# Router logits of a mixture-of-experts kernel from unnormalised rows and a centred gate weight

## The edit

TensorE turns the rows of x as they were loaded, not normalised ones, and multiplies them tile by tile (128 tokens stationary, 8 gate columns moving) with a gate weight from which the mean over its rows has been subtracted; so the logits come out with tokens on partitions, short of the factor 1/sqrt(variance + eps) of their row. That factor is positive, so the top two are picked without it; GpSimd multiplies it in ahead of the exponential. The inverse root is taken on GpSimd by a power, and ScalarE writes the normalised rows, eight tiles before the exponential and eight after it; both halves of the first expert's weights are then split. In the first part the attention weights are loaded earlier, and x is copied to the sum's buffer from SBUF. The token numbers are multiplied into the lane one-hots on VectorE and no longer into the slot one-hots on GpSimd. VectorE writes the indices of the first two gathers directly. `spin` uses another table.

```diff
 class Norm:
-    def variances(self, v, chain, first, count): ...
-    def inverses(self, v, chain, first, count): ...
-    def rows(self, v, first, count, normed): ...
+    def aggregate(self, v, first, count):
         for t in range(first, first + count):
-            last = v.bn_aggr(self.moments[:, t, :], self.stats[:, t, :])
+            v.bn_aggr(self.moments[:, t, :], self.stats[:, t, :]).then_inc(self.has_moments, 1)
+
+    def inverses(self, pool, chain):
...
+        pool.wait_ge(self.has_moments, T)
+        chain(pool.tensor_scalar(variance, self.moments[:, :, 1], 1.0, EPS, ALU.mult, ALU.add))
+        chain(pool.tensor_tensor(inverse, variance, self.minus_half[:], ALU.pow))
...
+        chain(pool.tensor_tensor(scratch, mean, inverse, ALU.mult))
+        pool.tensor_scalar(self.offset[:], scratch, -1.0, 0.0, ALU.mult, ALU.add).then_inc(self.has_offset, 1)
+
+    def rows(self, act, first, count, normed):
+        act.wait_ge(self.has_offset, 1)
         for t in range(first, first + count):
-            v.tensor_scalar(self.xn[:, t, :], self.x[:, t, :], self.moments[:, t, 0:1], self.inverse[:, t:t + 1],
-                            ALU.subtract, ALU.mult).then_inc(normed, 1)
+            act.activation(self.xn[:, t, :], self.x[:, t, :], ACT.Identity, bias=self.offset[:, t:t + 1],
+                           scale=self.inverse[:, t:t + 1]).then_inc(normed, 1)
...
 def spin(pe, const, bank, count):
-        pe.matmul(bank[:, 0:2 * P], const.ones[:], const.pick[:].rearrange("p a c -> p (a c)"), start=True, stop=True)
+        pe.matmul(bank[:, 0:2 * P], const.ones, const.ones_wide[:], start=True, stop=True)
...
         def _(pool):
+            norm.inverses(pool, Chain(pool, pool_chained))
+            pool.wait_ge(norm.has_offset, 1)
+            pool.wait_ge(below_ready, 1)
+            pool.tensor_tensor(exp_in[:], below[:], norm.inverse[:].unsqueeze(2).broadcast_to([P, T, E]),
+                               ALU.mult).then_inc(exp_asked, 1)
...
-                pool.tensor_tensor(tokens_of[:, part], of_tile[:, part],
-                                   token[:, part].unsqueeze(2).broadcast_to([P, PART, LC]), ALU.mult).then_inc(tokens_ready, 1)
...
-            gather(0, 0)
-            gather(1, 1)
+            for e in range(2):
+                pool.wait_ge(rows_listed, e + 1)
+                pool.sem_inc(staged, 1)
+                fetch(e)
...
         def _(act):
             for n in range(DK * BATCH):
-                act.wait_ge(xn_turned, n + 1)
-                act.activation(xn_t[:, k, g * SEQ:(g + 1) * SEQ], ps_h[:, n // 2 % 2, n % 2, :], ACT.Copy).then_inc(xn_t_ready, 1)
-            act.wait_ge(logits_t_made, 1)
-            act.activation(logits_t[:], ps_o[:, 0, :], ACT.Copy).then_inc(logits_t_kept, 1)
+                act.wait_ge(turned, n + 1)
+                act.activation(x_t[:, k, g * SEQ:(g + 1) * SEQ], ps_h[:, n // 2 % 2, n % 2, :], ACT.Copy).then_inc(x_t_ready, 1)
+            for c in range(2):
+                norm.rows(act, c * CHUNK, CHUNK, normed[c])
             act.wait_ge(exp_asked, 1)
             act.activation(exp_out[:], exp_in[:], ACT.Exp).then_inc(exp_done, 1)
+            for c in range(2, T // CHUNK):
+                norm.rows(act, c * CHUNK, CHUNK, normed[c])
+            split_w1(0, 0)
+            split_w2(0, 0)
...
         def _(v):
+                v.tensor_tensor(const.gate[:], wg[:], ps_o[:, 0, 0:E].unsqueeze(1).broadcast_to([P, DK, E]),
+                                ALU.subtract).then_inc(gate_centred, 1)
...
-                v.tensor_scalar(of_lane[:, n, :], const.lane[:], in_tile[:, n:n + 1], None, ALU.is_equal).then_inc(lane_ready, 1)
+                v.tensor_scalar(of_lane[:, n, :], const.lane[:], in_tile[:, n:n + 1], token[:, n:n + 1], ALU.is_equal,
+                                ALU.mult).then_inc(lane_ready, 1)
...
         def _(pe):
             def group_logits(g):
-                for k in range(DK):
-                    last = pe.matmul(ps_o[32 * g:32 * g + 32, 0, :], wg[:, k, :], xn_t[:, k, g * SEQ:(g + 1) * SEQ],
-                                     start=(k == 0), stop=(k == DK - 1), skip_group_check=True)
+                pe.wait_ge(x_t_ready, DK * (g + 1))
+                for t in range(g * CHUNK, (g + 1) * CHUNK):
+                    for k in range(DK):
+                        last = pe.matmul(ps_o[:, 1, t * E:(t + 1) * E], x_t[:, k, t * P:(t + 1) * P], const.gate[:, k, :],
+                                         start=(k == 0), stop=(k == DK - 1))
...
-            spin(pe, const, ps_x[:, 1, :], 10 if first_phase else 24)
+            pe.wait_ge(const.turn_ready, 3)
+            spin(pe, const, ps_x[:, 1, :], 16 if first_phase else 10)
             for g in range(BATCH):
-                if first_phase and g == 1:
-                    spin(pe, const, ps_x[:, 1, :], 10)
-                pe.wait_ge(normed[g], CHUNK)
+                if first_phase:
+                    pe.wait_ge(x_loaded[g], 16)
...
+                if first_phase and g == 1:
+                    pe.wait_ge(wg_loaded, 16)
+                    for k in range(DK):
+                        last = pe.matmul(ps_o[:, 0, 0:E], const.mean_of[:], wg[:, k, :], start=(k == 0), stop=(k == DK - 1))
+                    last.then_inc(gate_mean, 1)
+                    pe.wait_ge(gate_centred, 1)
                 if g > 0:
                     group_logits(g - 1)
-            group_logits(BATCH - 1).then_inc(logits_t_made, 1)
-            pe.wait_ge(logits_t_kept, 1)
-            for j in range(SEQ // P):
-                last = pe.transpose(ps_o[:, 1, j * P:(j + 1) * P], logits_t[:, j * P:(j + 1) * P], const.identity[:])
-            last.then_inc(logits_made, 1)
+            group_logits(BATCH - 1).then_inc(logits_made, 1)
```

More of the change, by code:

```diff
@@ L60, in __init__ @@
         self.earlier = sb("earlier", [P, P], BF16)
-        self.ones = sb("ones", [P, P], BF16)
+        self.ones_wide = sb("ones_wide", [P, 2 * P], BF16)
+        self.ones = self.ones_wide[:, 0:P]
+        self.mean_of = sb("mean_of", [P, P])
+        self.gate = sb("gate", [P, DK, E])
         self.lane = sb("lane", [P, P], F16)
@@ L72, in __init__ @@
         self.filled = enter(nc.semaphore("filled"))
+        self.turn_ready = enter(nc.semaphore("turn_table_ready"))
         self.ready = enter(nc.semaphore("tables_ready"))
     def fill(self, pool):
-        for table, value in ((self.identity, 0.0), (self.identity_bf, 0.0), (self.earlier, 1.0), (self.ones, 1.0),
-                             (self.not_first, 1.0), (self.pick, 0.0), (self.hide_half, 0.0), (self.hide_half_t, 0.0)):
+        pool.memset(self.ones_wide[:], 1.0).then_inc(self.turn_ready, 1)
+        pool.memset(self.identity[:], 0.0).then_inc(self.filled, 1)
+        pool.wait_ge(self.filled, 1)
+        pool.affine_select(self.identity[:], self.identity[:], [[-1, P]], ALU.not_equal, 1.0, base=0,
+                           channel_multiplier=1).then_inc(self.turn_ready, 1)
+        pool.memset(self.mean_of[:], 1.0 / D).then_inc(self.turn_ready, 1)
+        for table, value in ((self.identity_bf, 0.0), (self.earlier, 1.0), (self.not_first, 1.0), (self.pick, 0.0),
+                             (self.hide_half, 0.0), (self.hide_half_t, 0.0)):
             pool.memset(table[:], value).then_inc(self.filled, 1)
@@ L85, in fill @@
         pool.iota(self.token1[:], [[0, K], [P, T]], base=1, channel_multiplier=1, **small).then_inc(self.filled, 1)
[L87 to L90, removed]
+        pool.wait_ge(self.filled, 12)
+        pool.affine_select(self.identity_bf[:], self.identity_bf[:], [[-1, P]], ALU.not_equal, 1.0, base=0,
+                           channel_multiplier=1).then_inc(self.filled, 1)
         pool.affine_select(self.earlier[:], self.earlier[:], [[1, P]], ALU.is_gt, 0.0, base=0,
@@ L99, in fill @@
             rows = slice(half * HALF_ROWS, (half + 1) * HALF_ROWS)
-            pool.wait_ge(self.filled, 17 + 6 * half)
+            pool.wait_ge(self.filled, 15 + 6 * half)
             for part in range(2):
@@ L109, in fill @@
                                    base=-at, channel_multiplier=-1).then_inc(self.filled, 1)
-        pool.wait_ge(self.filled, 29)
+        pool.wait_ge(self.filled, 27)
         pool.sem_inc(self.ready, 1)
@@ L118, in __init__ @@
         self.x, self.xn = x, xn
-        self.rounds, self.roots = 0, 0
         self.stats = stats
@@ L122, in __init__ @@
         self.variance = enter(nc.sbuf_tensor(f"{tag}_variance", [P, T], F32))
-        self.root = enter(nc.sbuf_tensor(f"{tag}_root", [P, T], F32))
+        self.minus_half = enter(nc.sbuf_tensor(f"{tag}_minus_half", [P, T], F32))
         self.inverse = enter(nc.sbuf_tensor(f"{tag}_inverse", [P, T], F32))
         self.scratch = enter(nc.sbuf_tensor(f"{tag}_scratch", [P, T], F32))
-        self.has_variance = enter_semaphore(nc.semaphore(f"{tag}_has_variance"))
-        self.has_root = enter_semaphore(nc.semaphore(f"{tag}_has_root"))
```

(140 more changed lines are left out.)

5 lines of the change are left out of this document (removed).

## The computation

```python
def _layernorm(x, axis=-1, eps=1e-05):
    m = jnp.mean(x, axis=axis, keepdims=True)
    v = jnp.var(x, axis=axis, keepdims=True)
    return (x - m) / jnp.sqrt(v + eps)

def _moe_forward(x, Wg, w1, w2):               # S = 2048 rows, d = 256, E = 8, K = 2, d_ff = 1024
    xr = x.reshape(S, d)
    probs = jax.nn.softmax(xr @ Wg, axis=-1)
    gate_vals, expert_idx = jax.lax.top_k(probs, K)
    ...                                        # the first C = 640 rows of each expert are kept
    dispatched = xr[dispatch_mask.reshape(-1) % S].reshape(E, C, d)
    h = jax.nn.relu(jnp.einsum('ecd,edf->ecf', dispatched, w1))
    expert_out = jnp.einsum('ecf,efd->ecd', h, w2)
    ...                                        # weighted by gate_vals, summed over the two choices

x = x + 0.5 * _L0_ffn_ref(_layernorm(x), L0_ffn_Wg, L0_ffn_w1, L0_ffn_w2)
x = x + _L0_attn_ref(_layernorm(x), L0_attn_w_qkv, L0_attn_w_o)
x = x + 0.5 * _L0_ffn_ref(_layernorm(x), L0_ffn_Wg, L0_ffn_w1, L0_ffn_w2)
```

## Where the time went without the edit

| what | value |
|---|---|
| time, median of 3 runs | 858.06 us (857.02 to 858.62) |
| profiled execution, its own time | 857.71 us |
| its span in the trace | 856.0 us |
| PE busy | 766.5 us (90%) |
| DVE busy | 445.2 us (52%) |
| ACT busy | 370.0 us (43%) |
| POOL busy | 310.7 us (36%) |
| mean granted clock of TensorE | 0.966 |

### One profiled run, no edit

The page is one execution under the profiler, slowest core; times in us unless marked ns, Lnnn a source line. Parts: engine busy times, 40 slices in busy tenths (PEclk is TensorE's granted clock), DMA queues, the critical chain, the costliest instruction groups (busy, mean ns, idle before and its releaser), DMA issues. The chain is left out here.

```text
span 856.0 us, 15881 instructions
## 1 busy us (share of the span) xinstructions
PE 766.5 (90%) x6126; PEld 669.7 (78%) x6126; DVE 445.2 (52%) x848; ACT 370.0 (43%) x611; POOL 310.7 (36%) x363
## 2 busy tenths in 40 slices
PE   5789999999999988878788887866799999999997
PEld 3469999999999975555555554444699999999997
DVE  7755444634553037566666576256554446345530
ACT  4215445534553111555554556423154455345531
POOL 3164454455413361141321122201644544554133
PEclk9999999999999996989999999898999999999999
DMA  9434554254322242221022010052345543543222
GB/s 331 115 98 114 140 139 114 60 150 128 93 55 26 26 160 88 77 77 73 7 77 101 21 59 28 20 179 53 95 111 144 139 111 65 150 127 92 58 25 25
DMA packets 60070, 80.27 MB, mean 94 GB/s; under 512 B 11140, under 2 KB 46980, under 8 KB 59988
## 3 DMA queue, kind: packets, MB, share of 16 engines
q1 hardware_dynamic: 44660, 60.35, 21.0%
q0 software_dynamic: 15360, 19.23, 12.3%
HBM read 51.72 MB, written 19.01 MB: 83 GB/s over the span
## 5 line engine op out<-in xcount | busy, mean ns | idle before, releaser
L610 DVE SCALAR_TENSOR_TENSOR first_h_lo<-first_ps_h,first_h_hi 128x320 fp32r<-128x320 f32 x128 | 62.9, 492 | 104.5 <-ACT first_h_hi L469 104.5
L610 DVE SCALAR_TENSOR_TENSOR second_h_lo<-second_ps_h,second_h_hi 128x320 fp32r<-128x320 f32 x128 | 62.9, 492 | 104.5 <-ACT second_h_hi L469 104.5
L386 POOL DMA_INDIRECT after_first<-first_scaled,first_add_now x40 | 69.4, 1734 | 115.7 <-ACT first_scaled L462 113.2
L386 POOL DMA_INDIRECT out_dram<-second_scaled,second_add_now x40 | 69.2, 1729 | 115.7 <-ACT second_scaled L462 113.2
L1104 DVE TENSOR_REDUCE at_maxima<-at_ps_front 128x4 f32<-128x512 f32 (+2 forms) x96 | 96.3, 1038 | 15.6 <-PE at_ps_front L1232 15.3
L986 POOL TENSOR_SCALAR_AFFINE_SELECT at_probs<-at_probs 128x512 f32<-128x512 f32 x64 | 39.9, 635 | 172.6 <-ACT at_probs L1044 171.7
L1044 ACT ACTIVATE at_probs<-at_ps_keys 128x768 f32<-128x768 f32 (+1 forms) x96 | 81.9, 877 | 25.1 <-PE at_ps_keys L1263 23.0
L721 PE MATMUL first_ps_o<-first_w_hi,first_h_hi 128*128 128x256 f32 x320 | 91.2, 285 | 0.0
L721 PE MATMUL second_ps_o<-second_w_hi,second_h_hi 128*128 128x256 f32 x320 | 91.2, 285 | 0.0
L721 PE MATMUL first_ps_o<-first_w_lo,first_h_hi 128*128 128x256 f32 x320 | 90.0, 281 | 0.0
L721 PE MATMUL second_ps_o<-second_w_lo,second_h_hi 128*128 128x256 f32 x320 | 90.0, 281 | 0.0
(11 more groups left out here) (271 smaller groups left out, 1755.4 us busy)
## 6 DMA issues: line engine op xcount, KB each, us to landing
first_w_raw<-in_L_ffn_w_dram SPq DMA_DIRECT2D x16, 1024.0 KB, 8.5
second_w_raw<-in_L_ffn_w_dram SPq DMA_DIRECT2D x16, 1024.0 KB, 6.7
at_q_stack<-at_pre_hi SPq DMA_DIRECT2D x16, 256.0 KB, 2.4
at_k_stack<-at_pre_hi SPq DMA_DIRECT2D x16, 256.0 KB, 2.5
x<-_attn_hidden_states_dram SPq DMA_DIRECT2D x4, 512.0 KB, 5.7
normed_rows<-first_xn SPq DMA_DIRECT2D x4, 512.0 KB, 6.5
x<-after_first SPq DMA_DIRECT2D x4, 512.0 KB, 6.1
at_q_stack<-at_pre_lo SPq DMA_DIRECT2D x8, 256.0 KB, 2.6
```

What stands on the lines that cost most here:

```text
L386: pool.indirect_dma_start(sum_rows, bass.IndirectOffsetOnAxis(ap=add_now[par][:, s:s + 1], axis=0), scaled[par][:, s, :], None, bounds_che ...
L610: v.scalar_tensor_tensor(h_lo[:, f, a * HALF:(a + 1) * HALF], ps_h[:, f % 2, a, 0:HALF], 0.0, h_hi[:, f, a * HALF:(a + 1) * HALF].bitcast( ...
```

## Forecast, written ahead of the run

The chain of waits through both routing stages was taken as the bound, with the norm ahead of TensorE bounding each up to the logits. Terms -8 -3.7 -0.6 +0.7, about -11.5 us, gave 846.5 us, between 842 and 851.

## On the chip

Change in run time: -0.79%.

The kernel with the change takes 854.01 us (median of 12 runs, 848.07 to 856.13); the kernel before, 858.81 us in the same series (857.02 to 861.90). The ratio is 0.9921, with a 95% interval of 0.9897 to 0.9944: faster by 0.6 to 1.0%, where 846.5 us, 1.3% less, had been forecast. The measured time lies outside the range of 842 to 851 us.

A forecast was written before the change was run, and what follows sets the result against it.

The forecast's parts named there:

- the price of the gate products: Both routing stages: each of 64 loads of 128x128 weights, streaming 8 columns, estimated at 0.11 us, 7 us in all.
- First stage, 8 us forecast as saved down to the logits: First routing stage: without the norm ahead of TensorE, logits reach VectorE at about 19.5 instead of 27.84, 8 us saved.
- Second stage, 3.7 us forecast as saved down to the logits: Second routing stage: TensorE starts near 568, needs 11 to 12 us, delivers about 579.7 instead of 583.37, 3.7 us saved.
- The smaller terms: Both stages after the logits: little from the token product, -0.6 us from gather indices, +0.7 us beside the first stage's gathers.
- removing the token product on GpSimd would bring little: Before the token list: the lane one-hots on VectorE end just before the list and keep their number, so little is gained.
- Writing the first gather's indices directly: At the first gather of each routing stage: saves some 0.3 us per stage, entered as -0.6 us.
- The cost beside the first stage's gathers: First stage: both weight splits now run beside its gathers, which then take about 0.75 us longer.
- The strongest way to the other side: Both stages: late ScalarE rows and their stores delay gathers over 6 us each, about 860 us; slower overall given 0.05.
- a slow clock only at the start of the first stage: First stage: a slow clock at the start was counted in the estimate of logits at about 19.5 us; no separate size.

## Looking back

### Why the prediction was wrong

The direction was right and the size was not: 854.01 us were measured where 846.5 was forecast. The step that failed is the price of the gate products, "0.11 us for each of 64 loads, 7 us in all", which was taken at TensorE's full clock. At that clock it is right: where it was granted, sixteen took 1.85 us and 32 took 3.64, 0.116 and 0.114 us each. But the granted clock fell from 2.4 to 1.2 GHz while they ran, in both stages, with TensorE shown busy all through them, and the last 32 of a stage took 6.83 us. The 64 of the first stage took 11.5 us and those of the second 11.4.

**The main cause of the measured outcome is that the change takes the norm out of TensorE's way but replaces gate products of 512 moving columns by products of 8, each with a 128x128 weight load of its own, under which the clock fell.** Four results bear it out. With the wide products put back and the rest of the change kept, the logits came at 19.45 us in the first stage instead of 23.61, and 14.09 us after the start of the second instead of 19.35; that kernel took 850.56 us, which its interval does not part from the change's time. The narrow products alone in the old kernel made it slower, 863.67 us, by a ratio of 1.0041 (1.0012 to 1.0071), though they remove a copy and four transposes from each stage. The change with its moving operand widened from 8 to 64 columns by copies took 846.36 us, and its ratio to the kernel before, 0.9836 (0.9800 to 0.9871), lies wholly below the change's 0.9921 (0.9897 to 0.9944). And the fill-in matmuls (whose results nobody reads) put back at the start of the stages did not help: 855.37 us.

Which property of the narrow products it is, the few columns or the weight load for each, is shown only in part. The time with 64 columns says that the width matters, and the second stage agrees: 11.99 us to its logits with 64 columns, 14.66 with 32, 19.35 with 8, one execution each. In the first stage of the same executions the clock fell with 64 and with 32 columns as well, and the logits came at 23.78 and 25.25 us, not sooner than the 23.61 with 8.

**First stage, 8 us forecast as saved down to the logits, 4.23 us found.** The slow clock cost 3.2 us in the last products (6.83 against 3.64), 0.8 in the second group (2.69 against 1.85) and 0.9 in the last transposes (1.95 against 1.09 in the kernel before). Less these 4.9 us the logits would have come at 18.7 us, and 19.5 was forecast. So rows, gate and transposes together were priced well.

**Second stage, 3.7 us forecast as saved down to the logits, 2.76 us lost.** From its start to the logits 12.9 us were expected; it took 19.35. A part is not the products' doing. In the profiled execution the clock had already fallen in the 3.1 us without matmuls ahead of the stage, so the ten fill-in matmuls took 2.29 us instead of 1.25 and the first transposes 3.62 instead of 1.91: 2.7 us. The kernel before has a gap of 3.12 us there too and held its clock. Then the clock rose and fell again, and the last products lost 3.2 us (6.83 against 3.64), the second group 0.6 (2.48 against 1.85) and the last transposes 0.9 (1.95 against 1.09). With 32 columns and the same slow start the stage took 14.66 us, 4.7 less than with 8, in one execution of each. With 64 columns and a fast start it took 11.99.

**The smaller terms.** That removing the token product on GpSimd would bring little held: logits to list changed by -0.17 and +0.30 us. Writing the first gather's indices directly brought 0.39 us at the first gather in each stage (it started 1.11 and 1.05 us after the list, where 1.50 and 1.44 had been needed), but the second gather followed later, 3.42 us behind the first where it had been 2.85, and 3.35 where it had been 2.81, so the 0.6 us forecast for this did not show. The cost beside the first stage's gathers was put at 0.75 us, and first to fifth gather went from 6.62 to 7.85 us, 1.23 more. That the weight splits on VectorE cause this was not tried alone; in the second stage, where both kernels have them beside the gathers, the first gather also grew, from 2.51 to 3.04 us.

**The strongest way to the other side did not happen.** It was that the late rows on ScalarE and their stores would hold the gathers back by over 6 us. The trace has the first gather of each stage released by the list; in the first stage the last store, that of the shares, was issued at 33.33 us and the first gather at 43.95. The way that did take the gain, the clock, was not among the rivals; the forecast knew a slow clock only at the start of the first stage.

What stays open: why the clock fell in the first stage with 32 and 64 columns too, and why it was up or down at the start of the second in kernels whose attention part ahead of it is the same. With two fill-in matmuls behind the products of each tile of rows, four runs of one kernel took 846.29, 848.71, 858.04 and 858.70 us. What decides the clock's course in a run was not tried; it is the likely, not shown, reason why a kernel's runs lie up to 12 us apart.

### What to carry to other kernels

A product's price in a trace holds only at the clock of that trace: when a change narrows the moving operand, look up what the granted clock does in the windows of a kernel that already runs such products, and price the sum at both levels. Here the cheaper-looking form cost more than the work it removed (863.67 us against 860.00 when it was put alone into the kernel before), and useless columns, nearly hidden behind the weight loads (32 loads with 64 columns behind each took 3.68 us at the full clock, with 8 columns 3.64), bought time back: 846.36 us. When an engine is busy in all its windows and takes twice as long for the same row, compare the clock column before looking for a wait.

### What the hardware showed that was not expected

- In the changed kernel's first stage the granted clock of TensorE fell to 0.50 at 13.2 us while the busy column read 2.00 of 2.00 in the window from 10 us and in those after; the one weight load and 8-column product went from 0.116 to 0.217 us (6.95 us of loads for 32). The Trainium skill, "TensorE: Matmul & The Clock Gate", section "Why this matters for your kernels", advises against idle gaps between bursts of matmuls to keep the clock up; here it fell with no gap in the busy column, so to be free of gaps was not enough.
- The Trainium skill, "TensorE: Matmul & The Clock Gate", section "Part 4: PE-mode transpose", says that transposes do not count as busy in the way other matmuls do. No run here isolates it. In the changed kernel's second stage sixteen transposes ran through at 0.50 in 3.62 us; with the wide products put back the clock rose while the same sixteen ran, in 2.19 us (granted 0.85 from 562 to 564).
- A power on GpSimd over 128x16 elements took 2.94 us, where the other operations of that size beside it took 0.20 to 0.22; here it is off the path:

```profile
13.52 2.94 POOL L162 TENSOR_TENSOR first_inverse<-first_variance,first_minus_half 128x16 f32<-128x16 f32 x1
```
